# Projecting the second batch of an attention kernel early, into idle tiles, and rotating it later

## What was changed

The second batch's tokens are loaded right after the constants, ahead of the stack copies, and their high and low parts go to `x1T`, idle until the first layer norm, instead of overwriting `xt`. The projections m = 6 to 9 move from units 22, 34, 42, 53 to 5, 11, 19, 22, the second batch's v from 25 and 26 to 8 and 14. ACT copies each such projection in one piece into an idle tile (`kept`: `xraw`, `hT`); at units 28, 40, 48, 59 it writes the swapped halves from there, and POOL's first multiplication reads `kept`. m = 3 gets a third buffer in the last part of the `pr` ring, and is read out of its bank before high parts of m = 1 and 2; POOL makes the second batch's low parts ahead of its rotation. The decoder's Gram matrix moves from units 12 to 16 to before unit 0, in place of 12 idle matmuls. All stack copies are issued by SP (POOL issued five of m = 0 and 1), and the three later weight loads still follow the stack of m = 3. The high parts of these weights are at units 16, 22, 25, 27 instead of 19, 21, 22, 24.

```diff
-    (0, QUERY, 1, 0, HALF, 0, HALF), (0, KEY, 1, 0, S, 1, 0),
+    (0, QUERY, 1, 0, HALF, 0, HALF), (0, KEY, 1, 0, S, 2, 0),
...
-BEFORE = {3: (1,), 4: (0,), 5: (2,), 6: (3,), 7: (4, 5), 8: (6,), 9: (7,)}
+BEFORE = {4: (0,), 5: (2,), 6: (1,), 7: (4, 5), 8: (6,), 9: (7,)}
...
-ROWS, POOL_ROWS = range(len(KPARTS)), {0: (0, 2, 4), 1: (3, 5)}
...
-QK_AT = (-6, -5, -4, -3, 0, 3, 22, 34, 42, 53)
-V_AT = ((-1, -2), (25, 26))
-GRAM_AT = 12
-GRAM_READ, CONSTS_AT = 18, 44
...
+QK_AT = (-8, -7, -6, -5, 0, 2, 5, 11, 19, 22)
+V_AT = ((-3, -4), (8, 14))
+KEPT_AT = {6: 28, 7: 40, 8: 48, 9: 59}
+GRAM_AT = -2
...
-ROPE_AT, WEIGHTS_AT, X_AT = (7, 9), (19, 21, 22, 24), 11
+ROPE_AT, WEIGHTS_AT = (13, 21), (16, 22, 25, 27)
...
-QK_READ, ROTATE, HIGH, MIDDLE = PIECES["qk"], PIECES["qk"] + 2, PIECES["qk"] + 7, PIECES["qk"] + 9
+QK_READ, ROTATE, HIGH, MIDDLE = PIECES["qk"], 2, 7, 9
...
-PROLOGUE_WARM = (9, 12)
+PROLOGUE_WARM = 9
...
+        tokens_of = (xt, x1T)
+        homes = (xraw[:, 0, :], xraw[:, 1, :], hT[:, 0:2, :].rearrange("p m s -> p (m s)"),
+                 hT[:, 2:4, :].rearrange("p m s -> p (m s)"))
+        kept = dict(zip(POOL_ROPE[3:], homes))
...
+        spare = pr[:, PR_RING - 1]
+        ropes = (turning[:, 0, 0], turning[:, 0, 1], spare[:, 0, 0:2, :].rearrange("p a s -> p (a s)"))
+        rems = (turning[:, 1, 0], turning[:, 1, 1], spare[:, 0, 2:4, :].rearrange("p a s -> p (a s)"))
+        thirds = (parts[:, 0], parts[:, 1], spare[:, 1, :, :].rearrange("p a s -> p (a s)").bitcast(
+            BF16).rearrange("p (k s) -> p k s", s=S)[:, 0:len(PART), :])
...
-            for m in DVE_ROPE:
-                stack(sp, m, [t for t in ROWS if t not in POOL_ROWS.get(m, ())], stack_in)
             for c in range(EC):
                 sp.wait_ge(xlo_st[0], c + 1)
                 load_x(1, c)
+            load_raw(sp, 4, decT)
+            for m in DVE_ROPE:
+                stack(sp, m)
             sp.wait_ge(one_st, 1)
             sp.dma_start(ks[STACK:STACK + MROWS, :, :, :].rearrange("p b h s -> p (b h) s"),
                          one[:, :].unsqueeze(1).to_broadcast([MROWS, B * H, S])).then_inc(one_in, 16)
-            stack(sp, POOL_ROPE[0], ROWS, stack_in)
+            stack(sp, POOL_ROPE[0])
...
             def rotate(m):
-                was_emptied(pool, ("qk", m))
+                if m in kept:
+                    pool.wait_ge(swap_st[m], 1)
+                else:
+                    was_emptied(pool, ("qk", m))
                 buf, cols = place(m)
-                r, z, part = rope[:, buf, cols], rem[:, buf, cols], parts[:, buf, :, cols]
-                nc.gpsimd.tensor_tensor(r, r, cos[:, tokens(m)], ALU.mult).then_inc(turn_st[m], 1)
+                r, z, part = ropes[buf][:, cols], rems[buf][:, cols], thirds[buf][:, :, cols]
+                nc.gpsimd.tensor_tensor(r, kept.get(m, r), cos[:, tokens(m)], ALU.mult).then_inc(turn_st[m], 1)
...
-            stack(pool, 0, POOL_ROWS[0], pool_stack_in)
             pool.wait_ge(whi_st, 1)
             low(wv[:, LO], wv_raw, wv[:, HI], wvlo_st)
-            stack(pool, 1, POOL_ROWS[1], pool_stack_in)
             pool.wait_ge(trig_in, 16 * 2)
-            rotate(POOL_ROPE[0])
             low_x(1)
-            for m in POOL_ROPE[1:3]:
+            for m in POOL_ROPE[0:2]:
                 rotate(m)
             add_identity()
+            rotate(POOL_ROPE[2])
             for u in range(END):
                 for k, at in enumerate(WEIGHTS_LOW_AT):
                     if u == at:
                         low_weight(k + 1)
                 for m in POOL_ROPE[3:]:
-                    if u == QK_AT[m] + ROTATE:
+                    if u == KEPT_AT[m] + ROTATE:
...
+                if i == PR_RING - 1 and k == 0:
+                    stacked(act, POOL_ROPE[0])
...
+            def keep_qk(m):
+                if m == POOL_ROPE[-1]:
+                    act.wait_ge(wlo_st, 1)
+                empty(copy(kept[m], read_out(act, ("qk", m))[:, :]), ("qk", m))
+            def swap_kept(m, piece):
+                buf, cols = place(m)
+                if piece == 0:
                     for k in BEFORE[m]:
                         act.wait_ge(left_st[k], 2)
-                    copy(rope[:, buf, cols], ps)
-                elif piece == 1:
-                    copy(rem[0:64, buf, cols], ps[64:P, :], scale=-1.0)
+                    copy(rems[buf][0:64, cols], kept[m][64:P, :], scale=-1.0)
                 else:
-                    empty(copy(rem[64:P, buf, cols], ps[0:64, :]), step)
+                    copy(rems[buf][64:P, cols], kept[m][0:64, :]).then_inc(swap_st[m], 1)
...
             high_weight(0)
+            high_x(1)
+            store_qk(3, 0)
             high_part(1)
+            store_qk(3, 1)
+            store_qk(3, 2)
             middle_part(1)
             high_part(2)
-            for piece in range(3):
-                store_qk(3, piece)
             middle_part(2)
             for j in (1, 0):
                 store_v(0, j)
             high_part(3)
+            store_gram()
+            store_wb()
             middle_part(3)
...
-                if u == GRAM_READ:
-                    store_gram()
-                    store_wb()
-                if u == X_AT:
-                    high_x(1)
                 for m, at in zip(POOL_ROPE[1:3], ROPE_AT):
-                    if u == at:
+                    if u == QK_AT[m] + QK_READ:
                         for piece in range(3):
                             store_qk(m, piece)
-                    if u == at + 7:
+                    if u == at:
                         high_part(m)
-                    if u == at + 9:
+                    if u == at + 2:
                         middle_part(m)
...
                 for m in POOL_ROPE[3:]:
-                    if 0 <= u - QK_AT[m] - QK_READ < 3:
-                        store_qk(m, u - QK_AT[m] - QK_READ)
-                    if u == QK_AT[m] + HIGH:
+                    if u == QK_AT[m] + QK_READ:
+                        keep_qk(m)
+                    if 0 <= u - KEPT_AT[m] < 2:
+                        swap_kept(m, u - KEPT_AT[m])
+                    if u == KEPT_AT[m] + HIGH:
                         high_part(m)
-                    if u == QK_AT[m] + MIDDLE:
+                    if u == KEPT_AT[m] + MIDDLE:
...
+            def decoder(_):
+                ps = begin(("gram",))
+                pe.wait_ge(raw_in[4], 16)
+                for m in range(BLOCKS):
+                    for c in range(EC):
+                        ins = mm(ps[:, tok(m)], dec_raw[:, c, tok(m)], dec_raw[:, c, tok(m)],
+                                 c == 0, c == EC - 1)
+                end(ins, ("gram",))
...
-                if u == 0:
-                    keep_warm(PROLOGUE_WARM[1], unused, zeros[:, 0:P], zeros[:, 0:S])
```

More of the change, by code:

```diff
@@ L80 @@
 DVE_ROPE, POOL_ROPE = (0, 1, 2), (3, 4, 5, 6, 7, 8, 9)
-ROWS, POOL_ROWS = range(len(KPARTS)), {0: (0, 2, 4), 1: (3, 5)}
-QK_AT = (-6, -5, -4, -3, 0, 3, 22, 34, 42, 53)
-V_AT = ((-1, -2), (25, 26))
-GRAM_AT = 12
-GRAM_READ, CONSTS_AT = 18, 44
+QK_AT = (-8, -7, -6, -5, 0, 2, 5, 11, 19, 22)
+V_AT = ((-3, -4), (8, 14))
+KEPT_AT = {6: 28, 7: 40, 8: 48, 9: 59}
+GRAM_AT = -2
+CONSTS_AT = 44
 RESIDUAL_AT = 48
@@ L100 @@
 NORM = (48, 84)
-PIECES = {"qk": 6, "v": 6, "gram": BLOCKS, "encode": 4, "score": 5, "loss": 2, "finish": 2}
+PIECES = {"qk": 6, "v": 6, "encode": 4, "score": 5, "loss": 2, "finish": 2}
 WEIGHTS_LOW_AT = (16, 24, 41, 27)
-ROPE_AT, WEIGHTS_AT, X_AT = (7, 9), (19, 21, 22, 24), 11
+ROPE_AT, WEIGHTS_AT = (13, 21), (16, 22, 25, 27)
 STACK_AT = (22, 33, 39, 50, 58, 67)
-QK_READ, ROTATE, HIGH, MIDDLE = PIECES["qk"], PIECES["qk"] + 2, PIECES["qk"] + 7, PIECES["qk"] + 9
+QK_READ, ROTATE, HIGH, MIDDLE = PIECES["qk"], 2, 7, 9
 LAST = (B - 1, 1)
-PROLOGUE_WARM = (9, 12)
+PROLOGUE_WARM = 9
 def ffn_at(b, j):
@@ L130 @@
 STARTS |= {("qk", m): at for m, at in enumerate(QK_AT)}
-STARTS |= {("gram",): GRAM_AT, ("wb",): GRAM_AT + BLOCKS}
+STARTS |= {("gram",): GRAM_AT, ("wb",): GRAM_AT + 1}
 for b in range(B):
@@ L156 @@
 FIRST = STARTS[STEPS[0]]
-HELD = {"maxima": 0, "qk": QK_READ + 2, "v": PIECES["v"], "gram": BLOCKS + 1, "wb": 1, "turn_o": 1, "turn_y": 2, "output": 2,
+HELD = {"maxima": 0, "qk": QK_READ + 1, "v": PIECES["v"], "gram": 1, "wb": 1, "turn_o": 1, "turn_y": 2, "output": 2,
         "turn_x": 2, "encode": PIECES["encode"] + 1, "score": PIECES["score"] + 1, "loss": 2, "down": 1}
@@ L218, in build @@
         turning = sb("turning", [P, 2, 2, S])
-        rope, rem = turning[:, 0], turning[:, 1]
         parts = sb("parts", [P, 2, 3, S], BF16)
@@ L286, in build @@
         stack_in = [sem(f"stack_in{m}") for m in range(len(PROJECTIONS))]
-        pool_stack_in = {m: sem(f"pool_stack_in{m}") for m in POOL_ROWS}
         mrow_in = [sem(f"mrow_in{q}") for q in range(QUARTERS)]
@@ L330, in build @@
         part_st = [sem(f"part_st{m}") for m in range(len(PROJECTIONS))]
+        swap_st = {m: sem(f"swap_st{m}") for m in POOL_ROPE[3:]}
```

(62 more changed lines are left out.)

## The computation

```python
q = (x @ w_q.T).reshape(b, s, H, HD)      # b = 16, s = 512, H = 16, HD = 16
k = (x @ w_k.T).reshape(b, s, H, HD)
v = (x @ w_v.T).reshape(b, s, H, HD)
q = _apply_rope(q, cos, sin)
k = _apply_rope(k, cos, sin)
att = softmax(jnp.einsum('bqhd,bkhd->bhqk', q, k) / sqrt(HD))
y = jnp.einsum('bhqk,bkhd->bqhd', att, v).reshape(b, s, H * HD)
x = _layernorm(x + y @ w_o.T)
x = _layernorm(x + ffn(x))                # ffn with the adapter of least loss
```

## Where the time went without the edit

| what | value |
|---|---|
| time, median of 3 runs | 221.41 us (221.35 to 221.56) |
| the profiled execution's own time | 221.22 us |
| its span on the slowest core | 219.4 us (cores: 217.0 to 219.4) |
| TensorE (PE) busy | 197.1 us, 90% |
| VectorE (DVE) busy | 143.3 us, 65% |
| ScalarE (ACT) busy | 121.5 us, 55% |
| GpSimd (POOL) busy | 63.5 us, 29% |
| first matmul of the maxima pass (unit 0) | 23.16 us |
| PE busy, granted clock, 36 to 48 us | 10.83 of 12 us, 0.57 |
| PE, DVE, ACT busy, 48 to 62 us | 13.44, 10.17, 12.25 of 14 us |
| PE, DVE, ACT busy, 62 to 78 us | 14.19, 12.63, 13.19 of 16 us |

### One profiled run, no edit

One profiled execution on the slowest core, in us unless ns is written; L12 is line 12 of the kernel. 1 busy time (PEld: TensorE's weight loads), 2 busy tenths in 40 slices (PEclk: granted clock), 3 DMA queues, 4 the chain that ended last, 5 costly groups with the idle time before them and its releaser, 6 DMA issues.

```text
span 219.4 us, 4218 instructions; the slowest of 8 cores (217.0 to 219.4 us)
## 1 busy us (share of the span) xinstructions
PE 197.1 (90%) x1557; PEld 131.1 (60%) x1557; DVE 143.3 (65%) x325; ACT 121.5 (55%) x261; POOL 63.5 (29%) x76
## 2 busy tenths in 40 slices
PE   7889786799997898998999999899998999999990
PEld 2657354277543444554588655477857656999870
DVE  3586894757769668878862998975574450357355
ACT  2135371488888979656564655847447488203110
POOL 2081757784668664511000000100000110011003
PEclk9999998579999999997999999999999999999998
DMA  5934578300167342166000000000000001000102
GB/s 122 269 114 150 123 176 202 96 1 1 47 169 193 101 119 73 54 181 108 4 3 0 0 3 3 0 4 1 0 4 1 3 12 39 0 0 4 48 0 96
DMA packets 16344, 13.86 MB, mean 63 GB/s; under 512 B 3666, under 2 KB 14867, under 8 KB 16259
## 3 DMA queue, kind: packets, MB, share of 16 engines
q1 hardware_dynamic: 16132, 13.14, 22.6%
q0 software_dynamic: 192, 0.46, 0.7%
HBM read 6.12 MB, written 1.05 MB: 33 GB/s over the span
## 4 chain that ended last, share of the span: by engine, by line
PE 60%; DVE 14%; ACT 8%; POOL 7%; issue 5%; DMA 4%; SPq 1%; DVEq 0%; ACTq 0%; POOLq 0%
PE work L1058 23%; PE ps_o L1058 13%; PE ps_s L1058 11%; PE ps_m L1058 9%; DVE mx L804 5%; DMA oT<-wkT 4%; ACT pr L572 3%; ACT turning L565 2%; ACT parts L565 1%; DVE x L881 1%; POOL turning L514 1%; POOL turning L516 1%; POOL turning L513 1%; POOL xt L488 1%; PE work L1176 1%
## 5 line engine op out<-in xcount | busy, mean ns | idle before, releaser
L804 DVE TENSOR_REDUCE mx<-ps_m 128x1 f32<-128x512 f32 x128 | 84.9, 686 | 34.7 <-PE ps_m L1058 33.5
L572 ACT ACTIVATE pr<-ps_s 128x512 f32<-128x512 f32 x128 | 74.6, 599 | 39.7 <-PE ps_s L1058 38.5
L1058 PE MATMUL ps_m<-ks,qs 96*128 96x512 bf16 x128 | 51.6, 405 | 6.4 <-DVE mx L804 3.4
L1058 PE MATMUL ps_s<-qs,ks 98*128 98x256 bf16 x256 | 50.8, 283 | 3.7 <-ACT pr L572 3.3
L525 POOL TENSOR_TENSOR rstd<-ve,mhalf 128x1 f32<-128x1 f32 x16 | 8.5, 548 | 113.5 <-DVE ve L876 113.5
L1058 PEld LDWEIGHTS ps_s<-qs,ks 98*128 98x128 bf16 x256 | 18.2, 100 | 24.7 <-ACT pr L572 12.1
L1058 PE MATMUL work<-xt,wqkv 128*128 128x512 f32 (+1 forms) x60 | 29.0, 560 | 2.3 <-ACT xt L565 0.8
L1058 PE MATMUL ps_o<-pr,vs 128*17 128x256 f32 x512 | 30.7, 380 | 0.0
L1058 PEld LDWEIGHTS ps_m<-ks,qs 96*128 96x128 bf16 x128 | 12.9, 101 | 17.6 <-DVE mx L804 12.4
L1058 PEld LDWEIGHTS ps_o<-pr,vs 128*17 128x17 f32 x512 | 13.4, 97 | 14.3 <-issue 4.7
L565 ACT ACTIVATE parts<-turning 128x512 bf16<-128x512 f32 (+1 forms) x20 | 10.8, 544 | 18.7 <-POOL turning L516 11.8
(11 more groups left out here) (132 smaller groups left out, 244.7 us busy)
## 6 DMA issues: line engine op xcount, KB each, us to landing
ks<-parts SPq DMA_DIRECT2D x22, 128.0 KB, 2.4
qs<-parts SPq DMA_DIRECT2D x12, 128.0 KB, 2.4
qs<-parts SPq DMA_DIRECT2D x21, 64.0 KB, 2.0
xraw<-xT SPq DMA_DIRECT2D x4, 256.0 KB, 4.1
x<-x SPq DMA_DIRECT2D x1, 1024.0 KB, 7.3
out<-x SPq DMA_DIRECT2D x4, 256.0 KB, 2.2
turning<-wup SPq DMA_DIRECT2D x1, 520.0 KB
x<-decT SPq DMA_DIRECT2D x1, 512.0 KB, 8.5
```

The lines of the kernel that those rows point to most:

```text
L572: nc.scalar.activation(pr[:, i % PR_RING, k % 2, 2 * (k // 2):2 * (k // 2) + 2, :], ps_s[:, k % 2, :, :], ACT.Exp, scale=float(HD) ** -0.5 ...
L804: nc.vector.tensor_reduce(mx[:, h // HC, k % 2, h % HC:h % HC + 1], ps_m[:, k % 2, :], AX_X, ALU.max).then_inc(mx_st, 1)
L1058: return nc.tensor.matmul(dst, lhsT, rhs, start=first, stop=last, skip_group_check=True)
```

## A guess before measuring

Two bounds were named: unit 16 waiting for the stack of m = 3, with a low clock before exp, and TensorE, 89 to 96% busy from 48 us. Gains of 3 and 2.5 us sum to 5.5 us less: 216.0 us, between 213.2 and 219.3.

## On the chip

Change in run time: +1.9%.

The kernel after takes 224.95 us (median of 4 runs, 224.34 to 227.60) beside 221.49 us for the kernel before (4 runs): a ratio of 1.0186, with a 95% interval of 1.0149 to 1.0223. It is slower by some 3.5 us where 5.5 us less was forecast. Now and then an execution of any of these kernels runs longer with some cores at a lower clock; the ratios leave such executions out.

The account below looks back on a forecast made before the run.

Parts of the forecast that it names:

- The start of unit 0 would come up to 1 us later: Before unit 0: up to 1 us later, as SP takes over POOL's five issues and ACT has the second batch's tokens first.
- the 3 us that exp was to gain: Start of exp: at about 43 us instead of 46.17, through the third buffer, with W_o still following the stack of m = 3.
- The third buffer has m = 3 rotated 3.5 us earlier and its last copy issued by 30.5 us, so unit 16 no longer stands at a low clock: Ahead of unit 16: m = 3 rotated about 3.5 us earlier, copies issued by about 30.5 us, landing near unit 16 (about 33.8).
- The projections fit beside maxima that DVE paces: Maxima units before exp: the moved projections fit in, with DVE setting the pace at 0.6 us per unit.
- After 48 us the freed TensorE time is worth 2.5 us: Units 28 to 60: TensorE loses near 7 us; ACT then bounds at about 29 us plus POOL waits, of 32.7; 2.5 counted.
- The way to slower: ACT blocked by W_o at unit 16 and by POOL's rotation of m = 5: Unit 16 on: ACT waits, TensorE stalls at low clock, exp no earlier, ACT's copies cost the rest: 222.5 us; slower 0.09.

## Looking back

### Why the prediction was wrong

The main cause of the measured outcome, against the kernel before, is the granted clock after exp has begun. On every core it is at one half for the first and for the third values group (32 matmuls each). Exp begins at 45.5 us after and at 45.7 before; from there to the last exp after needs 140.0 us and before 136.8, and these 3.2 us make up the difference of the spans (221.3 and 218.2 us, medians over cores). The first values group has 1.2 to 1.7 us of them (3.12 to 3.62 us instead of 1.92 for its 32 matmuls), the third 0.9 to 1.7 (2.82 to 3.60).

What shows it is load for TensorE and nothing else: each maxima matmul of units 25 to 59 issued twice, with the same result. Added to the kernel after, it had both groups back at 1.92 us on seven of eight cores; the two stretches that hold them (exp 0 to 12 and 24 to 28, counted from the exp of unit 24 as 0) became 2.1 and 1.2 us shorter, the others 1.5 us longer, so that the way from the first to the last exp fell from 140.0 to 138.2 us. With the start mended as well (POOL held back until DVE is done with m = 1, the Gram matrix's bank read earlier by ACT), both groups were at 1.92 us on all eight cores, and the way was 1.2 us shorter than without the added matmuls. The times of whole executions confirm this only weakly: 219.81 us with them and 220.32 without, within each other's intervals, and added to the kernel after they gave 221.38 to 225.90 us with a median of 225.27, no less than the 224.95 without them.

The second cause is the start: it is why no gain stood against this loss. Mended in this way, with nothing else changed, it took the kernel from 224.95 to 220.32 us, which is more than the net loss.

Step by step:

- *The start of unit 0 would come up to 1 us later.* It came 4.4 us later (27.7 instead of 23.3, by the start of DVE's first maxima, medians over cores). This step failed, and with it the 3 us that exp was to gain (it gained 0.2). The term looked at the issue of DMAs and at ACT, not at POOL's new work beside DVE's rotation. DVE's instructions of 0.42 to 0.69 us took 1.48 to 1.75 us while POOL computed; with POOL held back they took 0.42 and 0.69 again and unit 0 began at 22.6 us instead of 27.7. The trace of before already had it: the addition of two 128x512 tiles took 1.28 us at 15.56 us, while POOL computed from 14.98 to 16.28, and the 128x256 subtraction at 22.57 us took 1.22 beside POOL's rotation, while its twin at 14.31 took 0.43. The Trainium skill, "SBUF — State Buffer", section "Who interferes with whom", says that a DVE instruction with two SBUF inputs contends with a GpSimd instruction that reads SBUF and that the later one is held up; the trace agrees (0.69 to 1.68 us), and also in that DVE's maxima over PSUM kept their 686 ns.
- *The third buffer has m = 3 rotated 3.5 us earlier and its last copy issued by 30.5 us, so unit 16 no longer stands at a low clock.* The first half failed. POOL began the rotation 3.5 us earlier (18.3 instead of 21.8 us, medians over cores), but it ran beside DVE's work and waited for ACT, its last instruction ended at 29.5 us as before (29.6), and the last copy was issued at 31.8 instead of 31.4. Yet unit 16 did not wait for it, as unit 0 was late too, and the second half held: from unit 0 to exp 0 the kernel needs 17.8 us instead of 22.4. These 4.6 us were eaten by the late start. With the start mended, exp began at 42.1 us, 3.6 us before the kernel before; 3 was forecast. That size is near by a route that was not the forecast's: unit 16 itself came no earlier (35.5 us, before 34.8), and the whole gain lies behind it, where unit 16 to exp 0 takes 6.6 us at the full clock instead of 10.9 mostly at the half clock. The Gram matrix, gone from there too, is part of it; no run parts the two.
- *The projections fit beside maxima that DVE paces.* Only in part: the first fifteen units take 9.4 us before and 11.2 after, and still 12.0 with the mended start and doubled maxima, where on the slowest core TensorE had the full clock from 20 to 48 us and was busy for 7.29 of 8 us from 28 to 36. With pieces of projections between them the maxima matmuls follow each other at 0.70 us at the full clock and at 0.88 at the half clock, where DVE's pace before was 0.60: TensorE paces them. About 2 us of what unit 16 no longer costs go here.
- *After 48 us the freed TensorE time is worth 2.5 us.* It cost 3.2 instead; this is the step that made the kernel slower. At the full clock something of the kind is there: 0.9 us from exp 12 to 24 and 0.9 from exp 28 to 40. But the estimate priced the passes at the full clock that the kernel before had there (1.00, with TensorE busy for 13.44 of 14 us) and kept that clock when it took them away; exp of units 28 to 60, which was to take 2.5 us less, took 35.5 us instead of 32.9. After, from 50 to 54 us TensorE had about 0.6 us of matmuls in units of 1.3 to 1.6 us behind ACT, and at 54.8 us the clock was at the half rate. The forecast had even said that ACT takes over the bound, and did not ask what TensorE's clock does when TensorE waits. The Trainium skill, "TensorE: Matmul & The Clock Gate", section "What's actually happening", has the clock pass between 1.2 and 2.4 GHz by how busy the array has been; the trace agrees, with 0.61 us for two matmuls that take 0.39 at full rate.
- *The way to slower: ACT blocked by W_o at unit 16 and by POOL's rotation of m = 5.* This was not what happened. On the slowest core ACT read W_o at 39.54 us with no wait shown ahead of it, and it waited 0.26 us ahead of m = 5's middle part. That exp would start no earlier came true, for another reason.

What stays open: with the clock held and the start mended, the way from first to last exp (138.2 us) is still 1.4 us longer than before (136.8). The 35 added matmuls are part of it, and so may be ACT's denser work from exp 0 to 12, where 1.0 us is lost even at the full clock; the runs do not part the two. Another 0.7 us of it arises only behind exp 40, where nothing was added, and has no explanation here. Nor is it shown what decides on a given core. With the second batch's projections put back late and nothing else changed (223.68 us) three cores still fell to the half clock at the third group. One of these and one that kept the full clock ran the same matmuls there, with the same wait of 1.3 us for DVE ahead of them.

### What to carry to other kernels

Work moved out of a stage that TensorE bounds can leave it idle behind the next engine, and here its clock fell just where a block of matmuls came: price the block at the half clock (here 3.62 us instead of 1.92), or see that the stage keeps enough matmuls. When work is moved to GpSimd or earlier on it, look at what VectorE does on SBUF tiles at that time, and in the trace of before for the same instruction with two lengths. In a kernel of in-order engines a wait that is freed can uncover the next one in program order, here first the store of v, then the bank of the Gram matrix.

### What the runs showed of the hardware

- Instructions of DVE with two SBUF inputs are stretched to 2.4 to 3.5 times their length beside a running chain of POOL's (0.69 to 1.68, 0.42 to 1.49 us), and POOL's own are longer too (1.44 to 1.72 us where the same shapes took 1.26 alone). Size did not help: an addition of 1x8 elements took 1.25 us beside a POOL instruction of 1.26.
- Thirty-five redundant matmuls of 512 columns cost less than the low clock that they prevented: exp 0 to exp 127 was 1.2 us shorter with them (139.3 and 138.2 us), and 1.8 us shorter with the late start (140.0 and 138.2 us).
- The cores of one execution differ in it: with the projections back late, the third values group took 1.92 us on five cores and 3.50 to 3.58 us on three, and the slower cores set the time.
